# Layer 2 of a graph attention kernel: one head per sweep, 2048 rows per pass, finishing on VectorE

## The diff under test

Layer 2 gets a function of its own. It runs four sweeps of one head each, four passes of 2048 rows per sweep: again 16 passes of 16 blocks, and again 64 pairs of products per block. The edge bytes for it are stored as -64 (fp8 minus two) in place of 64, so that the edge product already has the sign that the 132-column product is to be added to, and the third, negated kind of values falls away. The mask is made in place by one instruction that ANDs the comparisons with 0x40404040 and with the edge words. Three of four blocks are whole, the fourth has an XOR over all its rows. There are four mask buffers in place of two. ScalarE compares 2, 2, 3 and 3 of the four column tiles of a block. The weighing of values, in 16 quarters of a head, and the finishing of a pass are VectorE's; GpSimd keeps only the power for the layer norm. Passes are written out, with no loops of registers.

```diff
@@ -808,7 +808,7 @@
 
                     dve.wait_ge(edge_stored[out], p.before * (16 * nb // OUT_SLOTS)
                                 + 16 * (c // OUT_SLOTS + 1))
-                    nc.vector.tensor_scalar(next_edge[out][:, :], adj_sb[slot][:, :], 0.0, ON,
+                    nc.vector.tensor_scalar(next_edge[out][:, :], adj_sb[slot][:, :], 0.0, -ON,
                                             ALU.not_equal, ALU.mult).then_inc(next_edge_ready, 1)
...
+ON_WORDS = 0x40404040
+MASKS = 4
+EDGES = 4
+ACT_TILES = (2, 2, 3, 3)
+WHOLE = (True, True, True, False)
+QUARTERS = 4
...
+        s_rows = sb("s_rows", [P, 2, rows], FP32)
+        mask = [sb(f"mask{i}", [P, JB * rows], I8) for i in range(MASKS)]
+        neg = sb("neg", [P, JB * rows], I8)
+        edge = [sb(f"edge{i}", [P, JB * rows], I8) for i in range(EDGES)]
+        full = sb("full", [P, 2, QT, W], FP32)
+        rest = sb("rest", [P, 2, QT, W], FP32)
+        sums = sb("sums", [P, IT, 2, W], FP32)
+        low = sb("low", [P, IT, 2, W], FP32)
...
+            def load_edges(g):
+                _, c, _, k = at(g)
+                if g >= EDGES:
+                    sp.wait_ge(block_used, g - EDGES + 1)
+                sp.dma_start(edge[g % EDGES][:, :].rearrange("p (k n) -> p k n", k=strips),
+                             src[k, c, :, :, :]).then_inc(edge_in[g % EDGES], 16)
...
+            def compare(g, between=None):
+                p, c, _, _ = at(g)
+                if c == 0:
+                    act.wait_ge(rows_in[p % 2], 16 * (p // 2 + 1))
+                if g >= MASKS:
+                    act.wait_ge(block_used, g - MASKS + 1)
+                mine = act_tiles(g)
+                for k, t in enumerate(mine):
+                    if between:
+                        between(k, len(mine))
+                    last = nc.scalar.activation(tile_of(mask[g % MASKS], t), row_of(p), ACT.Sign,
+                                                bias=bias_of(g, t), scale=-1.0)
+                last.then_inc(above_act, 1)
...
+            def take_low(p, begin, end):
+                for b in range(begin, end):
+                    if b < BANKS - 1:
+                        act.wait_ge(bank_done, p * (BANKS - 1) + b + 1)
+                    else:
+                        act.wait_ge(block_used, (p + 1) * nb)
+                    nc.scalar.activation(of_bank(low, b), bank_sums(b, 1), ACT.Copy,
+                                         scale=1.0 / LIFT).then_inc(low_out, 1)
...
+            def weigh(s, q):
+                kept = (L.values[:, s, quarter(s, q), 0:2 * d].bitcast(FP32).unsqueeze(1)
+                        .broadcast_to([P, 2, QT, d]))
+                w = L.wgt[:, :, s, quarter(s, q), :]
+                if split_count(s, q) > 1:
+                    dve.wait_ge(rest_ready, split_count(s, q) - 1)
+                nc.vector.tensor_tensor(full[:, :, :, 0:d], kept,
+                                        w.broadcast_to([P, 2, QT, d]), ALU.mult)
+                nc.vector.tensor_copy(full[:, :, :, d:W], w).then_inc(full_ready, 1)
...
+            def compare(g):
+                p, c, _, _ = at(g)
+                if c == 0:
+                    dve.wait_ge(rows_in[p % 2], 16 * (p // 2 + 1))
+                if g >= MASKS:
+                    dve.wait_ge(block_used, g - MASKS + 1)
+                for t in dve_tiles(g):
+                    last = nc.vector.tensor_scalar(tile_of(mask[g % MASKS], t), row_of(p),
+                                                   bias_of(g, t), ON, ALU.is_gt, ALU.mult)
+                last.then_inc(above_dve, 1)
+
+            def keep_edges(g):
+                dve.wait_ge(edge_in[g % EDGES], 16 * (g // EDGES + 1))
+                dve.wait_ge(above_act, g + 1)
+                dve.wait_ge(above_dve, g + 1)
+                words = mask[g % MASKS][:, :].bitcast(I32)
+                nc.vector.scalar_tensor_tensor(words, words, ON_WORDS,
+                                               edge[g % EDGES][:, :].bitcast(I32),
+                                               ALU.bitwise_and,
+                                               ALU.bitwise_and).then_inc(pos_ready, 1)
+
+            def other_branch(g):
+                if g in lean:
+                    dve.wait_ge(pos_ready, g + 1)
+                    nc.vector.tensor_tensor(neg[:, :].bitcast(I32),
+                                            mask[g % MASKS][:, :].bitcast(I32),
+                                            edge[g % EDGES][:, :].bitcast(I32),
+                                            ALU.bitwise_xor).then_inc(neg_ready, 1)
+
+            def take_out(p, begin=0, end=BANKS):
+                if begin == 0 and p:
+                    dve.wait_ge(y_ready, p)
+                for b in range(begin, end):
+                    dve.wait_ge(low_out, p * BANKS + b + 1)
+                    nc.vector.tensor_tensor(of_bank(sums, b), bank_sums(b, 0), of_bank(low, b),
+                                            ALU.add).then_inc(bank_out, 1)
...
+            def finish(p):
+                s, k = passes[p]
+                factor = (L.factors[:, s, k * IT:(k + 1) * IT, 0, :].unsqueeze(3)
+                          .broadcast_to([P, IT, 2, W]))
+                total = sums[:, :, 0, :]
+                dve.wait_ge(bank_out, (p + 1) * BANKS)
+                link(nc.vector.tensor_tensor(sums[:, :, :, :], sums[:, :, :, :], factor, ALU.mult))
+                link(nc.vector.tensor_tensor(total, total, sums[:, :, 1, :], ALU.subtract))
+                link(nc.vector.reciprocal(inv[:, :], sums[:, :, 0, d]))
+                link(nc.vector.tensor_tensor(sums[:, :, 1, 0:d], sums[:, :, 0, 0:d],
+                                             inv[:, :].unsqueeze(2).broadcast_to([P, IT, d]),
+                                             ALU.mult))
+                dve.wait_ge(x_in, 16 * (p + 1))
+                mine = x_sb[:, :, s * d:(s + 1) * d]
+                last = nc.vector.tensor_tensor(mine, mine, sums[:, :, 1, 0:d], ALU.add)
+                if s < S - 1:
+                    last.then_inc(y_ready, 1)
+                    return
+                link(last)
...
+            for g in range(blocks):
+                p, c, _, _ = at(g)
+                for s, q in splits_at(p, c, split_begin, 0):
+                    weigh(s, q)
+                for s, q in splits_at(p, c, split_begin, 3):
+                    leave(s, q)
+                keep_edges(g)
+                if p and c == 1:
+                    take_out(p - 1, 0, BANKS // 2)
+                if g + 1 < blocks:
+                    compare(g + 1)
+                other_branch(g)
+                if p and c == 1:
+                    take_out(p - 1, BANKS // 2)
+                if p and c == 2:
+                    finish(p - 1)
+                if p and c == 4:
+                    normalise(p - 1)
...
+            for g in range(blocks):
+                p, c, s, _ = at(g)
+                pe.wait_ge(pos_ready, g + 1)
+                if g in lean:
+                    pe.wait_ge(neg_ready, lean_before(g) + 1)
+                if c * JB % QT == 0:
+                    pe.wait_ge(split_ready, split_count(s, c * JB // QT))
+                pos, edges = mask[g % MASKS], edge[g % EDGES]
+                for i in range(IT):
+                    b, within = divmod(i, per_bank)
+                    if c == 0 and within == 0 and p:
+                        pe.wait_ge(bank_out, (p - 1) * BANKS + b + 1)
+                    above_at, below_at = within * 2 * C, within * 2 * C + C
+                    for t in range(JB):
+                        j = c * JB + t
+                        at_col = ((i // (STRIP // P)) * JB + t) * STRIP + i % (STRIP // P) * P
+                        begin, end = j == 0, j == tiles - 1
+                        both = L.values[:, s, j, :]
+                        lhs = lambda m: m[:, at_col:at_col + P].bitcast(FP8)
+                        if g in lean:
+                            nc.tensor.matmul(banks[b][:, above_at:below_at], lhs(pos),
+                                             both[:, 0:C], start=begin and within == 0, stop=end,
+                                             skip_group_check=True)
+                            last = nc.tensor.matmul(banks[b][:, below_at:below_at + C], lhs(neg),
+                                                    both[:, C:2 * C], start=False, stop=end,
+                                                    skip_group_check=True)
+                        else:
+                            nc.tensor.matmul(banks[b][:, below_at:below_at + C], lhs(edges),
+                                             both[:, C:2 * C], start=begin and within == 0,
+                                             stop=False, skip_group_check=True)
+                            last = nc.tensor.matmul(banks[b][:, above_at:below_at + C], lhs(pos),
+                                                    both[:, 0:2 * C], start=False, stop=end,
```

(235 more changed lines are left out.)

## The computation

```python
    # layer 0 (one head)
    e = leaky_relu(e1 + e2.T, 0.2); e = where(A > 0, e, MASK_FILL)
    H = softmax(e, axis=1) @ Wh
    x = _layernorm(x + H)
    # layer 1 (4 heads of 32)
    h = (x @ W.T).reshape(n, H, HEAD_DIM)
    e = leaky_relu(e_src[:, None, :] + e_dst[None, :, :], 0.2)
    e = jnp.where((adj == 0)[:, :, None], -jnp.inf, e)
    alpha = jax.nn.softmax(e, axis=1)
    x = _layernorm(x + einsum('ijh,jhd->ihd', alpha, h))
```

## Where the time went without the edit

| what | value |
|---|---|
| median of 3 runs | 2758.8 us (2757.81 to 2761.59) |
| span of the profiled execution | 2759.6 us |
| TensorE matmuls busy | 2384.5 us (86%) |
| VectorE busy | 2639.1 us (96%) |
| ScalarE busy | 2089.5 us (76%) |
| GpSimd busy | 663.5 us (24%) |
| last instruction of layer 1 on VectorE starts | 1191.69 us |
| first masks of layer 2 on VectorE start | 1250.02 us |

### One profiled run, no edit

The page is one execution under the profiler, slowest core; times in us unless marked ns, Lnnn a source line. Parts: engine busy times, 40 slices in busy tenths (PEclk is TensorE's granted clock), DMA queues, the critical chain, the costliest instruction groups (busy, mean ns, idle before and its releaser), DMA issues. The chain is left out here.

```text
span 2759.6 us, 98992 instructions
## 1 busy us (share of the span) xinstructions
PE 2384.5 (86%) x41289; PEld 2201.8 (80%) x41289; DVE 2639.1 (96%) x3182; ACT 2089.5 (76%) x2749; POOL 663.5 (24%) x397
## 2 busy tenths in 40 slices
PE   4688888888888888846799999999988899999997
PEld 4567777777777777746799999999978899999997
DVE  6999999999999999958999999999999999999998
ACT  4766666666666666628899999999989898999895
POOL 2622222222222222202301110112232212121212
PEclk8999999999999999978999999999999999999998
DMA  5578888888888888832243333333323343334332
GB/s 194 209 283 310 322 319 316 316 316 315 318 317 317 317 318 317 298 90 89 94 125 110 103 124 125 114 112 111 117 94 98 122 128 110 109 122 127 110 110 71
DMA packets 220162, 525.60 MB, mean 190 GB/s; under 512 B 48000, under 2 KB 81600, under 8 KB 187072
## 3 DMA queue, kind: packets, MB, share of 16 engines
q1 hardware_dynamic: 219840, 520.58, 54.8%
HBM read 442.76 MB, written 77.76 MB: 189 GB/s over the span
## 5 line engine op out<-in xcount | busy, mean ns | idle before, releaser
L730 ACT ACTIVATE l_above<-l_s_rows,l_t_neg 128x1024 int8 (+3 forms) x2242 | 1946.8, 947 | 463.1 <-DVE l_pos L840 462.9
L939 PE MATMUL l_bank<-l_values,l_pos 128*128 128x258 f16 (+1 forms) x8192 | 1574.5, 236 | 182.2 <-DVE l_neg L847 148.0
L942 PE MATMUL l_bank<-l_values,l_neg 128*128 128x258 f16 (+1 forms) x8192 | 1572.6, 236 | 0.0
L930 PE MATMUL l_bank<-l_values,l_edge 128*128 128x66 f16 x12288 | 1361.5, 195 | 140.9 <-DVE l_pos L840 69.8
L934 PE MATMUL l_bank<-l_values,l_pos 128*128 128x132 f16 x12288 | 1364.9, 223 | 0.0
L930 PEld LDWEIGHTS l_bank<-l_values,l_edge 128*128 128x128 fp8e4 x12288 | 1124.4, 98 | 148.5 <-issue 101.4
L934 PEld LDWEIGHTS l_bank<-l_values,l_pos 128*128 128x128 fp8e4 x12288 | 1136.7, 98 | 0.2
L939 PEld LDWEIGHTS l_bank<-l_values,l_pos 128*128 128x128 fp8e4 x8192 | 809.7, 99 | 288.9 <-issue 173.7
L840 DVE TENSOR_TENSOR l_pos<-l_above,l_edge 128x1024 int32<-128x1024 int32 (+1 forms) x768 | 838.7, 1119 | 25.2 <-PE l_bank L934 16.2
L942 PEld LDWEIGHTS l_bank<-l_values,l_neg 128*128 128x128 fp8e4 x8192 | 802.5, 98 | 64.4
L824 DVE TENSOR_SCALAR l_above<-l_s_rows,l_t_neg 128x1024 int8 (+1 forms) x830 | 637.2, 821 | 1.3 <-issue 1.3
(11 more groups left out here) (74 smaller groups left out, 680.1 us busy)
## 6 DMA issues: line engine op xcount, KB each, us to landing
l_adj_sb<-adj SPq DMA_DIRECT2D x256, 1024.0 KB, 7.2
l_edge<-edge_bytes SPq DMA_DIRECT2D x256, 512.0 KB, 3.7
edge_bytes<-l_next_edge SPq DMA_DIRECT2D x256, 256.0 KB, 4.3
l_s_rows<-score_rows SPq DMA_DIRECT2D x32, 512.0 KB, 5.3
l_x_sb<-x SPq DMA_DIRECT2D x32, 256.0 KB, 7.0
l_feat_t<-x_t SPq DMA_DIRECT2D x8, 512.0 KB, 6.9
l_s_rows<-score_rows SPq DMA_DIRECT2D x16, 256.0 KB, 7.2
x<-l_y_sb SPq DMA_DIRECT2D x16, 256.0 KB, 8.3
```

The costliest lines, as they stand in the source:

```text
L730: last = nc.scalar.activation(above_part(m, h, t), above_row(p, c, h), ACT.Sign, bias=t_of(p, c, t, h), scale=-1.0)
L930: nc.tensor.matmul(neg_bank[:, below_col:below_col + C], edge[c % EDGE_SLOTS][:, at:at + P].bitcast(FP8), below, start=begin and h == 0, s ...
L939: nc.tensor.matmul(pos_bank[:, above_col:above_col + C], pos_mask, kinds[:, 0:C], start=begin and h == 0, stop=end, skip_group_check=H > 1)
L942: last = nc.tensor.matmul(neg_bank[:, below_col:below_col + C], neg[m][:, h - min(L.whole), at:at + P].bitcast(FP8), below, start=begin an ...
```

## Expected

VectorE was taken to bound layer 2 before, and all three engines to come out at 80 to 84 us a pass after. 1250 us of start, 1336 of VectorE work and 55 of allowance made 2641; predicted 2640, likely 2595 to 2700.

## On the chip

The kernel now needs 1.8% less time.

The kernel after takes 2709.7 us (median of 4 runs, 2706.4 to 2713.7) where the kernel before takes 2758.6 in the same comparison: ratio 0.982, 95% interval 0.981 to 0.984, so 49 us faster. That lies outside the predicted range of 2595 to 2700, and the gain is two fifths of the 119 us forecast. The span of the profiled execution is 2704.5 us.

A forecast was written before the change was run, and what follows sets the result against it.

The forecast's parts named there:

- VectorE sets the pace: Layer 2 before the change: VectorE busy 393 of 400 us, so it bounds the kernel, with TensorE close behind.
- 1336 us for VectorE's work: Layer 2 after: 82 us of VectorE work a pass, with finishing, weighing and layer norm, 1336 us in all.
- TensorE's floor: Layer 2's matmuls: 5.21 us a block, 1334 us for 256 blocks.
- the change leaves it alone: Layer 2's matmuls: as many whole and lean pairs and columns after, so TensorE's 1334 us stay.
- The prices of VectorE's and ScalarE's instructions: Layer 2 blocks: 2.2 us for the fused AND; 2048-column comparisons 1.2 us on VectorE, about 1.9 on ScalarE.
- The way to slower that was named: Layer 2's fused AND runs at half the plain rate, giving about 3200 us; chance of slower 0.05.
- The allowance of 55 us for engines that do not overlap: Layer 2 pass starts: VectorE's extra 9 us and emptying the banks cost 3 to 4 us a pass, 55 us.
- Taking the finishing off GpSimd: Layer 2: two ANDs, about 1.14 us each, took 4.12 us beside GpSimd's finishing; that stretching goes.
- the forecast spread it over the pass: Layer 2's VectorE work: about 4 us a pass for finishing, about 8 more in each of the last four for layer norm.
- The forecast's sum: Whole kernel: 1250 us up to the first masks, 1336 of VectorE work and 55 for imperfect overlap make 2641.

## Afterwards

### Why the prediction was right in direction and wrong in size

**The main cause of the measured 49 us** is that the change ends the two passes that opened a sweep of the kernel before. They took 111.4 and 115.1 us from first matmul to first matmul, with VectorE busy for all of that time, and their counterparts take 91.7 and 87.5: 47 of the 55 us by which the matmuls' stretch got shorter (55 between the two profiled executions, 49 between the medians). There, VectorE compared for the pass, took a larger share of the comparisons and split the values of a whole sweep of two heads, while GpSimd weighed them beside it; the matmuls waited 47 us inside these passes for split values. The change splits one head at a time, in the first pass and in the last pass ahead of each new sweep (the fourth, eighth and twelfth, 88.3 to 89.3 us each). With the second opening's splitting and weighing shrunk and its share of comparisons made normal, in the kernel before, the kernel took 2738.6 instead of 2759.4 us, and that pass 95.7 us instead of 115.1. The first opening was not tried alone. In the other passes gains and losses nearly cancel: waits at the start of a pass fell by 35 us and matmuls at the lower clock cost 23 less, but 37 us of gaps and 15 of a higher floor came in.

**"VectorE sets the pace" was the step that failed first.** It rested on one window, 1800 to 2200 us, with VectorE busy 393 of 400 us. That window holds the second sweep's opening. In the ordinary passes of the first sweep VectorE had 3 us of 89 to spare and TensorE was at its floor but for the boundary; in the second sweep VectorE had 1 to 2 us. So most of what VectorE was spared could not show: with the XOR of every fourth block cut to a sixteenth in the kernel after, 134 us off VectorE brought 14 us. The second to eighth passes gained 5 us in all. The forecast's 1336 us for VectorE's work came close to the measured stretch's floor by luck: VectorE was busy 1314 us, and TensorE's floor, which did set the pace, is 1340.

**The prices of VectorE's and ScalarE's instructions were right**: 2.2 us for the fused AND, 1.2 and 1.9 us for comparisons of 2048 columns, 1.25 us for the first step of finishing. The way to slower that was named, the fused AND at half rate, did not happen.

**TensorE's floor was nearly right, and "the change leaves it alone" was not.** The forecast was 5.21 us a block both ways, 1334 us. The measured floor is 5.625 us for a whole block and 4.055 for a lean one (the fourth, with the XOR), 192 and 64 times: 1340 us. Before, with 5.61 for a whole block and 4.735 for one with one whole head of two, 128 times each, it is 1324. The same pairs, grouped otherwise, cost 15 us more: a pair of 66-column products takes 63 ns in a lean block (4.055 / 64) and 60 in one of the latter ((4.735 - 2.805) / 32). Why stays open. It is not that such pairs follow their like: with the 132-column product cut to 66 columns, in the kernel after, blocks of 66-column pairs alone took 3.86 us, again 60 ns a pair.

**The allowance of 55 us for engines that do not overlap was too small.** The matmuls' stretch is 1431.6 us, 92 over its floor. Of these, by the trace, 37 are gaps inside blocks, 17 are waits at the start of a pass for banks to be emptied, 25 are waits in front of lean blocks for the second mask, and 13 are matmuls slower than the floor, at a granted clock of 1.2 GHz instead of 2.4 behind a stall. The gaps were not foreseen at all; with the edge loads cut, 60 us stood above the floor, close to the allowance. They come from edge loads and the fetching of the program together: the loads move 213 GB/s where they moved about 115 in an ordinary pass, and with them cut to a quarter all gaps were gone and the kernel took 2673.8 us, 36 less.

**Taking the finishing off GpSimd was credited to every pass, and it counts in few.** With GpSimd's finishing and layer norm shrunk in the kernel before, it took 2723.3 us, 36 less, nearly all of that in the second sweep, where the layer norm's long instructions held VectorE's comparisons (5.36 us instead of 2.08 for three) and then the matmuls for 3.1 us. The change gains 14 us in the tenth to thirteenth passes and loses 11 in the last three. There, finishing and the layer norm's statistics are one lump of 8.3 us on VectorE, and the matmuls wait 4.5 to 5.2 us behind it in each pass, 15 in all, where the forecast spread it over the pass; the kernel before waited about 11 there behind the layer norm. Another 13 us in these three passes are gaps inside blocks: with the edge loads cut to a quarter they take 274.6 us, as long as in the kernel before (274.0). With the finishing of the other 12 passes put back on GpSimd, the kernel after took 2714.6 us, a difference within the intervals.

**The end was left out.** The forecast added nothing behind the last matmul. There are 21.9 us: banks, finishing, layer norm and store, 5 more than before.

Together, 1251 us up to the first matmul, 1340 of floor, 92 over it and 22 at the end make the span of 2705. The forecast's sum was 2641, and the 64 us between are 37 of the allowance, 22 of the end, 4 of the floor and 1 of the start.

What stays open: why a pair costs 3 ns more in a lean block, what shortened the waits at the start of a pass, and whether smaller or slower edge loads could keep both the data and the gaps away.

### What to carry to other kernels

Before an engine is called the one that sets the pace, take the same window in several passes: a window that mixes an opening pass with ordinary ones shows an average that belongs to neither. Where TensorE, VectorE and ScalarE are as close to each other as here (84, 82 and 80 us of work a pass), price a change by the floor of the engine next in line and the stalls above it, and add the start and the tail. A layout that doubles the bytes loaded can cost matmul time even though no matmul waits for the loads. And count the gaps by kind before a pass is called unchanged: here waits that went and gaps that came hid each other.

### What the runs showed of the hardware

- The program is fetched in packets of 16,384 bytes, and beside heavy loads of data matmuls stand still for it. At 213 GB/s of data they did so 35 times for 36 us in all, with no semaphore in wait; at 70 GB/s, with the same program, never. The faster the matmuls, the more of it: 182 us when the 132-column product was cut to 66 columns. The Trainium skill, page "Advanced Engine Details and Errata", section "ISA Cache", gives cache lines of 16 KB, 256 instructions each. The size of the packets agrees, and a block here is 256 matmuls and weight loads.
- A product of 66 and one of 132 columns on fp8 weights take 88 ns as a pair. Two products of 66 columns take 63 ns in blocks where every pair is of `pos` and `neg`, but 60 ns where such pairs take turns with pairs of 66 and 132 columns, and 60 ns too where every pair is of the edge bytes and `pos`.
- Beside an instruction of GpSimd with 1024 columns, a VectorE comparison of 1024 columns took 2.4 us instead of 0.75 and ended 0.55 us behind it.
- VectorE's AND of two int32 tensors with a constant takes 2.29 us for 2048 words, as long as the plain XOR of 2048 words (2.28 us).
